# A two-layer decoder on eight cores: cross attention in two strips of 64 rows

### Which function is being tuned?

```python
# cross attention, H = 16 heads, HD = 8, 77 keys
q = heads(norm(x) @ Wq + bq)            # (16, tokens, 8)
k, v = heads(ctx @ Wk + bk), heads(ctx @ Wv + bv)
s = q @ k.T * HD ** -0.5                # layer 1: masked keys get -inf
x = x + merge(softmax(s) @ v) @ Wo + bo
# linear attention, in chunks of 64 tokens:
out[chunk n] = q[n] @ state[n - 1] + causal(q[n] @ k[n].T) @ v[n]
```

### Which lines change?

- A pair of banks is now one tile of two banks. The queries are projected in two calls of 128 rows (NP = 2) instead of four; a call holds two strips of 64 rows, and a strip holds two copies of one group's 32 features. In `q_shift` ScalarE writes the rounded queries to the lower 32 rows of each strip, and the shift rows come to its first 16 rows; in `q_both` VectorE writes the rounded queries to the upper 32 rows and what rounding lost to the lower 32.
- Every score is the sum of two matmuls of 64 rows, `k_high` times `q_both` and `k_low` times `q_shift`, for each strip.
- `cross_maxima` reduces two banks with one instruction; `copy_shift` is one call on ScalarE and one on VectorE for each half.
- The key products are made on GpSimd (`stack_keys`) instead of VectorE.
- The padding mask enters layer 1 by two more matmuls in each `maxima_scores`, and by a row of the low keys in `cross_scores`.
- `linear_values` takes chunks in pairs, even and odd alternating.
- The weight packs shrink, and all engines' lists of calls are ordered anew. The counts of the changed `keep_warm` lines sum to 61 before and 75 after.

```diff
-            def cross_queries(b, l, g):
-                act.wait_ge(xq_ps[b], NG * l + g + 1)
-                act.activation(q_stack[b][:, g, :], bank[b][g][:, 0:T], ACT.Identity, bias=w("b", f"bq{l}")[:, g:g + 1]
-                               ).then_inc(q_high[b], 1)
+            def cross_queries(b, l, p):
+                act.wait_ge(xq_ps[b], NP * l + p + 1)
+                act.activation(q_shift[b][:, p, :], bank[b][p][:, 0:T], ACT.Identity, bias=w("b", f"bq_low{l}")[:, p:p + 1],
+                               scale=w("b", "low_row")).then_inc(q_high[b], 1)
...
-            def cross_queries(b, l, g):
-                low = slice(WIN, 2 * WIN)
-                dve.wait_ge(q_high[b], NG * l + g + 1)
-                dve.scalar_tensor_tensor(q_stack[b][low, g, :], bank[b][g][low, 0:T], w("b", f"bq{l}")[low, g:g + 1],
-                                         q_stack[b][low, g, :].bitcast(F32), ALU.add, ALU.subtract
-                                         ).then_inc(q_low[b], 1)
-            def cross_maxima(b, l, c, g):
+            def cross_queries(b, l, p):
+                dve.wait_ge(q_high[b], NP * l + p + 1)
+                dve.scalar_tensor_tensor(q_both[b][:, p, :], bank[b][p][:, 0:T], w("b", f"bq{l}")[:, p:p + 1],
+                                         q_shift[b][:, p, :].bitcast(F32), ALU.add, ALU.subtract).then_inc(q_low[b], 1)
+            def cross_maxima(b, l, c, p):
...
-                dve.tensor_reduce(shift[b][:, c, g, 0:GH], bank[b][g][:, 0:GK].rearrange("p (h k) -> p h k", k=S2),
-                                  AX.X, ALU.max).then_inc(xa_max[b], 1)
+                dve.tensor_reduce(shift[b][:, c, :, 8 * p + 1:8 * p + 1 + GH],
+                                  two_banks[b][p][:, :, 0:GK].rearrange("p s (h k) -> p s h k", k=S2), AX.X, ALU.max
+                                  ).then_inc(xa_max[b], 1)
...
+            def stack_keys(l):
+                pool.wait_ge(pack_in["b"], 16)
+                pool.wait_ge(k_built[l], 3)
+                pool.tensor_tensor(k_high[l][:, :, :, :],
+                                   kx_high[l][:, :, :].bitcast(F32).unsqueeze(2).broadcast_to([P, NP, GH, S2]),
+                                   w("b", "high_of").unsqueeze(1).unsqueeze(3).broadcast_to([P, NP, GH, S2]), ALU.mult
+                                   ).then_inc(k_built[l], 1)
...
+            def maxima_scores(b, l, c, p):
...
+                if l:
+                    pe.wait_ge(mask_set, 5)
+                    pe.wait_ge(ones_set, 2)
+                    for s in range(2):
+                        pe.matmul(bank[b][2 * s + p][:, 0:GK], ones_b[strip(s), :],
+                                  mask_b[strip(s), :, :].rearrange("p h k -> p (h k)"), start=True, stop=False,
+                                  skip_group_check=True)
+                for s in range(2):
+                    pe.matmul(bank[b][2 * s + p][:, 0:GK], q_both[b][strip(s), p, tok(c)],
+                              k_high[l][strip(s), p, :, :].rearrange("p h k -> p (h k)"), start=not l, stop=False,
+                              skip_group_check=True)
+                for s in range(2):
+                    pe.matmul(bank[b][2 * s + p][:, 0:GK], q_shift[b][strip(s), p, tok(c)],
+                              k_low[l][strip(s), p, :, :].rearrange("p h k -> p (h k)"), start=False, stop=True,
+                              skip_group_check=True).then_inc(xa_ps[b], 1)
...
+            def cross_scores(b, l, r, strips):
...
+                for p in range(NP):
+                    for k, q in ((k_high, q_both), (k_low, q_shift)):
+                        for s in strips:
+                            mm = pe.matmul(halves(bank[b][1 + s])[0:hi - lo, p, :],
+                                           k[l][strip(s), p, :, :].rearrange("p h k -> p (h k)")[:, lo:hi],
+                                           q[b][strip(s), p, :], start=k is k_high, stop=k is k_low, skip_group_check=True)
+                            if p == NP - 1 and k is k_low:
+                                mm.then_inc(xs_ps[b], 1)
...
+            def linear_values(b, m):
...
+                pair = (2 * m, 2 * m + 1)
+                for n in pair:
...
                 for i in range(4):
                     for g in range(4):
                         h = 4 * g + i
+                        for n in pair:
+                            r = slice(CH * (n % 2), CH * (n % 2) + CH)
+                            mm = pe.matmul(bank[b][2 + n % 2][WIN * g:WIN * (g + 1), q_block(m, CH)], v_heads[b][r, m, h, :],
+                                           causal_p[b][r, m, CH * h:CH * (h + 1)],
+                                           start=((b, n) == (0, 0) and i == 0), stop=(i == 3), skip_group_check=True)
...
-            cross_scores(0, 0, 0, FIRST)
-            cross_scores(0, 0, 0, LAST)
+            cross_scores(0, 0, 0, BOTH)
...
-            cross_scores(1, 0, 2, FIRST)
-            cross_scores(1, 0, 2, LAST)
+            cross_scores(1, 0, 2, UPPER)
+            cross_scores(1, 0, 2, LOWER)
```

More of the change, by code:

```diff
@@ L47 @@
 NPAIR = NSTEP // 2
-SPLIT = 96
-STACK = SPLIT + GH
+NP = 2
+STRIP = P // 2
+SHIFTS = 16
 FF = 512
@@ L104, in sems @@
             return [sem(f"{name}_{b}") for b in range(NB)]
-        bank = [[ctx.enter_context(nc.psum_tensor(f"bank{b}{i}", [P, 512], F32)) for i in range(4)]
-                for b in range(NB)]
+        two_banks = [[ctx.enter_context(nc.psum_tensor(f"bank{b}{p}", [P, 2, 512], F32)) for p in range(2)] for b in range(NB)]
+        bank = [[two_banks[b][i % 2][:, i // 2, :] for i in range(4)] for b in range(NB)]
         packs = {}
@@ L246, in decoder_kernel @@
         gain_set = sem("gain_set")
[L248 to L251, removed]
+        (kx_done, k_built, q_high, q_low, xa_max, sT_done, sT_last, xexp_done, sums_done, xo_done) = (sems(n) for n in
+            ("kx_done", "k_built", "q_high", "q_low", "xa_max", "sT_done", "sT_last", "xexp_done", "sums_done", "xo_done"))
+        KX = (1, NP)
+        K_BUILT = 5
+        XA_PS = 2 * NP * NC + 1
         gelu_done = sems("gelu_done")
@@ L281, in decoder_kernel @@
         FIRST, LAST = (0, 1), (2, 3)
+        UPPER, LOWER, BOTH = (0,), (1,), (0, 1)
         NOW = slice(WIN, WIN + T)
@@ L292, in halves, with strip @@
             return t[:, 0:2 * T].rearrange("p (n t) -> p n t", n=2)
+        def strip(s):
+            return slice(STRIP * s, STRIP * (s + 1))
         def state_count(b, n):
@@ L823, in cross_setup_values @@
                                   w("b", "same_head").rearrange("p (r e) -> p r e", r=NR).unsqueeze(2)
-                                  .broadcast_to([P, NR, NG, WIN]), ALU.mult).then_inc(vx_done[l], 1)
+                                  .broadcast_to([P, NR, NG, WIN]), ALU.mult).then_inc(folded, 1)
             def cross_setup(l):
                 dve.wait_ge(pack_in["b"], 16)
-                dve.wait_ge(stack_set, 2 * l + 2)
                 dve.wait_ge(kx_done[l], KX[l])
[L831 to L840, removed]
+                dve.tensor_scalar(kx_high[l][:, :, :], kx[l][:, :, :], SCALE, None, ALU.mult).then_inc(k_built[l], 1)
+                dve.wait_ge(k_built[l], 1)
+                for s in range(2):
+                    low = slice(STRIP * s + WIN, STRIP * (s + 1))
+                    dve.scalar_tensor_tensor(kx_low[l][low, :, :], kx[l][low, :, :], SCALE, kx_high[l][low, :, :].bitcast(F32),
+                                             ALU.mult, ALU.subtract).then_inc(k_built[l], 1)
+                if l == 0:
                     dve.wait_ge(rows_in, 16)
@@ L844, in cross_setup @@
                                       ).then_inc(bv_added, 1)
[L845 to L849, removed]
-                                      w("b", "head_of").unsqueeze(1).unsqueeze(3).broadcast_to([P, 2, GH, S2]), ALU.mult
-                                      ).then_inc(vx_done[l], 1)
@@ L1319, in cross_setup_keys @@
                 keys = KV_BANKS[l][0]
[L1320 to L1333 removed]
+                for p in range(NP):
+                    mm = pe.matmul(keys[:, S2 * p:S2 * (p + 1)], w("b", f"wk{l}")[:, tok(p)], ctxT[:, 0:S2], start=True, stop=True)
+                if l == 0:
                     mm = pe.matmul(keys[:, BV_AT:BV_AT + P], w("b", "bv1"), w("b", "wo1"), start=True, stop=True)
@@ L1372, in transpose_shift @@
             def transpose_shift(b, l, c):
[L1373 to L1375 removed]
+                last = NP * (NC * l + NC - 1)
+                pe.wait_ge(xa_max[b], last + c + 1)
+                mm = pe.transpose(bank[b][0][:, tok(c)], shift[b][:, c, :, :].rearrange("p s i -> p (s i)"), ident)
                 if c == NC - 1:
@@ L1377, in transpose_shift @@
                     mm.then_inc(xa_ps[b], 1)
[L1379 removed]
+            def cross_scores(b, l, r, strips):
                 lo, hi = part(r)
[L1382 to L1394 removed]
+                for s in strips:
+                    if r:
+                        pe.wait_ge(xexp_done[b], NPAIR * l + 2 * r + s - 1)
```

(82 more changed lines are left out.)

436 lines of the change are left out of this document (181 added, 255 removed).

### Where does the old version spend its time?

The page is one execution under the profiler, slowest core; times in us unless marked ns, Lnnn a source line. Parts: engine busy times, 40 slices in busy tenths (PEclk is TensorE's granted clock), DMA queues, the critical chain, the costliest instruction groups (busy, mean ns, idle before and its releaser), DMA issues.

```text
span 137.9 us, 3432 instructions; the slowest of 8 cores (136.7 to 137.9 us)
## 1 busy us (share of the span) xinstructions
PE 131.8 (96%) x1377; PEld 89.5 (65%) x1377; DVE 88.3 (64%) x263; ACT 78.1 (57%) x180; POOL 15.7 (11%) x47
## 2 busy tenths in 40 slices
PE   5999999999999899999999999999999999999990
PEld 2376768768665665669896854885565755559790
DVE  0619999586489994516697869647599963343240
ACT  3136059087552968796979693013574979633250
POOL 7400000000204200020200446000220000000000
PEclk9999999999999999999999999999999999999999
DMA  4999992000000000000000000000000000000000
GB/s 111 154 294 302 370 328 104 7 5 0 2 0 5 0 0 0 5 0 0 0 5 2 0 0 5 0 5 5 0 0 0 0 5 0 0 0 0 5 2 21
DMA packets 2372, 6.00 MB, mean 44 GB/s; under 512 B 411, under 2 KB 948, under 8 KB 2228
## 3 DMA queue, kind: packets, MB, share of 16 engines
q1 hardware_dynamic: 2356, 5.78, 14.0%
HBM read 5.71 MB, written 0.07 MB: 42 GB/s over the span
## 4 chain that ended last, share of the span: by engine, by line
PE 78%; DVE 13%; ACT 4%; issue 2%; POOL 0%; DVEq 0%; ACTq 0%; POOLq 0%
PE bank L1191 12%; PE bank L1204 8%; PE bank L1391 5%; PE bank L1412 4%; PE bank L1400 4%; DVE shift L865 4%; PE bank L1497 3%; PE bank L1369 3%; PE bank L1263 3%; PE bank L1208 3%; DVE q_stack L857 3%; PE bank L1579 3%; PE bank L1278 3%; PE bank L1198 2%; PE bank L1493 2%
## 5 line engine op out<-in xcount | busy, mean ns | idle before, releaser
L1191 PE MATMUL bank<-zeros 128*128 128x512 bf16 x81 | 24.7, 415 | 1.4 <-POOL zeros L339 1.4
L1191 PEld LDWEIGHTS bank<-zeros 128*128 128x128 bf16 x81 | 8.2, 108 | 9.5 <-issue 4.0
L865 DVE TENSOR_REDUCE shift<-bank 128x4 f32<-128x308 f32 x32 | 13.0, 469 | 0.3
L416 ACT ACTIVATE lnv<-mv,eps 128x2 f32<-128x2 f32 x14 | 4.1, 294 | 15.6 <-DVE mv L735 15.6
L368 POOL TENSOR_TENSOR X<-X,rows 128x256 f32<-128x256 f32 x6 | 4.4, 730 | 70.6 <-DVE xn L739 70.6
L1369 PE MATMUL bank<-k_stack,q_stack 128*128 128x308 f32 x32 | 10.7, 379 | 0.4 <-DVE q_stack L857 0.4
L1391 PE MATMUL bank<-q_stack,k_stack 100*103 100x256 f32 (+1 forms) x48 | 10.6, 316 | 0.5 <-DVE q_stack L871 0.3
L482 ACT ACTIVATE q_stack<-bank,pack_b 128x256 fp32r<-128x256 f32 x16 | 7.3, 474 | 5.4 <-PE bank L1204 5.4
L739 DVE TENSOR_SCALAR xn<-X,mv,rstd 128x128 f32<-128x128 f32 x20 | 6.0, 342 | 6.3 <-ACT rstd L419 6.3
L1391 PEld LDWEIGHTS bank<-q_stack,k_stack 100*103 100x103 f32 (+1 forms) x48 | 6.8, 168 | 3.5 <-ACT probs L494 1.2
L1369 PEld LDWEIGHTS bank<-k_stack,q_stack 128*128 128x128 f32 x32 | 5.8, 189 | 4.6 <-DVE q_stack L857 3.1
(11 more groups left out here) (205 smaller groups left out, 270.8 us busy)
## 6 DMA issues: line engine op xcount, KB each, us to landing
pack_e<-in_pack_e SPq DMA_DIRECT2D x1, 1038.5 KB, 14.0
pack_b<-in_pack_b SPq DMA_DIRECT2D x1, 756.5 KB, 11.0
pack_b<-in_pack_b SPq DMA_DIRECT2D x1, 516.0 KB, 9.5
pack_c<-in_pack_c SPq DMA_DIRECT2D x1, 514.0 KB, 8.8
pack_d<-in_pack_d SPq DMA_DIRECT2D x1, 481.0 KB, 10.8
pack_a<-in_pack_a SPq DMA_DIRECT2D x1, 453.5 KB, 7.5
pack_a<-in_pack_a SPq DMA_DIRECT2D x1, 336.0 KB, 6.1
pack_m<-in_pack_m SPq DMA_DIRECT2D x1, 328.0 KB, 8.3
```

The lines of the kernel that those rows point to most:

```text
L865: dve.tensor_reduce(shift[b][:, c, g, 0:GH], bank[b][g][:, 0:GK].rearrange("p (h k) -> p h k", k=S2), AX.X, ALU.max).then_inc(xa_max[b], 1)
L1191: pe.matmul(target[:, :], zeros[:, 0:P], zeros[:, :], start=True, stop=True)
```

### How fast was the old version?

| | us |
|---|---|
| time, median of 3 runs (140.06 to 140.24) | 140.16 |
| profiled execution: its own time | 139.86 |
| its span (slowest of 8 cores; the others 136.7 to 137.7) | 137.9 |
| TensorE matmul busy | 131.8 (96%) |
| VectorE busy | 88.3 (64%) |
| ScalarE busy | 78.1 (57%) |
| GpSimd busy | 15.7 (11%) |
| of the chain that ended last: PE / DVE / ACT | 78% / 13% / 4% |
| of that chain: `keep_warm` (L1191) | 12% |

### Did it help?

New time over old: 0.9847, so faster.

The changed kernel ran in 0.9847 of the time of the kernel before, 95% interval 0.9814 to 0.9879: of 140.20 us on the same chip that is 138.05 us, 2.1 us less. A second measurement gave 0.9843 (0.9785 to 0.9902). Three of these eight executions are left out of the ratios: the profiled one of the first measurement (302.93 us, a filler matmul of 832 ns instead of 413), and two of 140.19 and 139.78 us, in which one core had a mean granted clock of 0.988 and 0.984. The first ratio so rests on two executions and the second on three (138.30, 138.19 and 136.87 us, a mean of 137.8).

A forecast was written before the change was run, and what follows sets the result against it. In cross attention VectorE was taken to set the pace ahead of the scores, TensorE behind them. Terms 0.3 - 0.2 + 0.7 + 0.2 gave 1.0 us off: 139.2 us, range 137.2 to 141.4.

The forecast's parts named there:

- linear values by chunk pairs: In linear values, 32 instructions take 0.58 us, 18 ns each, near the issuing cost whatever the strips; pairing gives 0.2 us.
- VectorE was taken to set the pace ahead of the scores: Cross attention ahead of scores: VectorE loses 3.5 us a layer, about half of it, 1.7 us, on the path.
- a two-bank maximum: Cross attention: sixteen maxima at 469 ns become eight at an estimated 0.79 us each, 7.5 to 6.3 us a layer.
- a correction: Query corrections in cross attention: four of eight, at 474 ns each, leave VectorE, 1.9 us a layer.
- Separate calls for the two strips: Cross attention scores, repeats 1 and 2: eight passes replace four, adding 2.0 us a layer, 1.4 where TensorE is full.
- What the masks cost: Cross attention, layer 1: masks add passes to the maxima, some 0.5 us on the path.
- cross attention was forecast at +0.3 and -0.2 us: Net of the cross attention terms: gains 0.3 us in layer 0 and loses 0.2 in layer 1.
- The keys on GpSimd and the smaller setup: Setups: 1.31 us of key products leave VectorE in each; with the smaller key setup, 0.7 us gained over both.
- The danger named: TensorE: if 3 us of fillers and 3.5 of passes miss waits, against 4 of saved projections, time ends near 142 us.

### Why was the prediction half right?

The direction was right, and the measured 138.05 us lies in the range of 137.2 to 141.4. The size was not: 1.0 us forecast, 2.1 measured. The main cause of the measured outcome is the linear attention stage: on the median core, linear values and the way from there to the next queries took 13.56 us before and 12.14 after, 1.42 of the 1.90 us that the stages lost. The forecast had put 0.2 us there. On the slowest core, which sets the time, halts of TensorE left 0.56 us of it (13.56 to 13.00), and 0.9 us came from the store of the output at the end (2.49 to 1.59 us), of which the forecast had nothing.

- **The step that failed: linear values by chunk pairs were taken to give 0.2 us, because 18 ns an instruction was read as the cost of issuing.** A pass took 12 ns in pairs: products in different 64 rows run side by side, 64 passes in 0.79 us, where 32 in one strip took 0.58. With the alternation alone taken back, the changed kernel went from 0.984 to 0.994 of the time before, 1.3 us (0.9 without three executions in which the slowest core had a mean clock of 0.988), and the stage to 8.05 us on all cores from 6.22 on cores without a halt. The chain of the kernel before had a warning: 32 passes of 256 columns on tiles of 32 rows by 64 columns took 1.05 us, where eight passes of full height take 1.92. The row of it (start us, us, what, L1476 being the causal products of the linear attention):

```profile
81.16 1.05 PE bank L1476 x32
```

- **The new order was not priced at all.** From the linear values to the queries of cross attention 1 the way fell from 6.11 to 5.32 us, and it stayed 5.32 with the alternation taken back; it was 6.33 with the pairs alone in the kernel before. So this 0.8 us is the order's. In this stretch the order also holds 11 fillers instead of 15, about 0.2 us each; whether these or the moved calls do it was not isolated. Pairs alone in the kernel before gave a ratio of 1.002, with a halt on every core, so that run does not show what they are worth there without halts.
- **VectorE was taken to set the pace ahead of the scores, worth 1.7 us a layer.** Its sizes were right (a two-bank maximum 797 ns against an estimate of 790, a correction 472), but the way to the first scores fell by 0.44 and 0.35 us only. With 1.0 us of reductions put back on VectorE the stages of one execution grew by 0.24. TensorE is full there with its own list, fillers included; VectorE's share, 11.12 of 14 us, is no proof of a pace. In these two stretches the changed kernel has 24 and 12 fillers where the kernel before had 17 and none, and no run took them out, so how short the stretches could be is open.
- **Separate calls for the two strips were taken to double the passes, 1.4 us in layer 0.** The stretch behind the scores grew by 0.21 us there and fell by 0.03 in layer 1: where ScalarE had freed both banks, eight passes took 0.66 us, four of full height 0.65 before. Where the lower strip's bank came free later it waited, and eight took 1.21. What the masks cost, taken at 0.5 us on the path of layer 1, was not isolated; the way to the scores fell by 0.35 us there and by 0.44 in layer 0, which has none. These errors and the one about VectorE cancel, which is luck: cross attention was forecast at +0.3 and -0.2 us, and its stages gave 0.2 (21.68 and 13.56 to 21.24 and 13.77) and 0.4 (20.58 to 20.20).
- **The keys on GpSimd and the smaller setup, 0.7 us.** The window stage grew by 0.36 us instead. GpSimd's products slow VectorE's two-operand work beside them by 1.3 us, nearly the 1.58 they would cost on VectorE; putting them back lengthened the stage by 0.24. The way through the second setup gave 0.14.
- **The end of the kernel was not looked at.** From the issue of the output's store to the end of the span the median fell from 2.18 to 1.60 us. It stayed at 1.60 or 1.61 in every variant of the changed kernel, and was 2.13 with the pairs alone in the kernel before. Before, a fetch of instructions runs beside the store; whether that is the cause was not tried.
- **The danger named, 14 more fillers and a time near 142 us, did not come.** TensorE's busy time fell by 1.9 us with them in it, and the two stretches that hold 19 more of them got shorter. Its sum was also short: 3 us of fillers and 3.5 of passes less 4 of projections is 2.5, which would be 142.7 us.

What the forecast lacked as a danger is what kept the gain down. Faster products run into the fetch of instructions: on four of eight cores in the profiled execution TensorE stood still for 1.2 to 1.7 us in the linear values, and three of the four are the slowest of all. A second brake is the clock: in two of eight executions one core had a mean granted clock of 0.984 or 0.988 and a span of 138.0 or 138.4 us (the ratios leave these out). With the block borders moved by 110 instructions the stage took 6.23 us on all cores, halts came up elsewhere, and the time stayed within the noise (0.983 against 0.984). The Trainium skill, Runtime: NRT & Kernel Launch, Instruction fetch mechanics, has blocks of 16 KiB or 256 instructions fetched while the current one runs; the trace agrees, with fetches of 16 KB and 256 records between borders. It also calls the fetch hidden by the pace of issue. Here it is not: 64 passes and their 64 weight loads went through in 0.79 us, and the halts are 256 instructions apart.

### What carries over to other kernels?

Price matmuls by the array rows they use, not by their place in the list: two strips of 64 rows overlapped here even when issued four passes after four (0.66 us for eight), if the banks of both were free, while 32 passes in a single strip took 0.58 us and 64 in two took 0.79. Whole chunks in turn, with products over 128 rows between them, did not overlap. Before making many small instructions faster, take the time between block borders of 256 instructions: two blocks of 3.6 and 3.8 us in a row made some cores stand still here, one of 3.87 us behind one of over 5 did not. An engine that is busy most of a stretch need not set its pace: check what its neighbour does in every gap. And when small differences count, compare both ends of the span too: here 0.58 us lay behind the last store's issue.

### What did the runs show of the hardware?

- A halt at one border brings the next: after 0.1 to 0.65 us at the first, 1.1 us followed at the second on all four cores so hit, since the fetch between began 2.5 us after the first border, on the other cores 0.7 to 1.1.
- The granted clock fell in mid-kernel in a variant of the change. With the chunks one after another instead of in pairs, on one core (136.4 us; per line the stretch, its length, busy us and instructions of PE, PEld, DVE, ACT and POOL, granted clock, DMA share, GB/s):

```profile
88.00:92.00 4.00, 4.00 (x129) 3.10 (x117) 1.85 (x8) 0.50 (x2) 0.00 (x0) 1.00 0.01 2
92.00:96.00 4.00, 4.00 (x46) 2.93 (x46) 1.72 (x7) 1.06 (x3) 0.00 (x0) 0.60 0.02 4
96.00:100.00 4.00, 4.00 (x20) 2.29 (x19) 2.58 (x11) 1.58 (x5) 0.72 (x1) 0.98 0.00 0
```

  From 92.8 us on it had the lower level, 1.2 GHz, for 3.4 us, right after the small products and with TensorE busy throughout, and the way from there to the next queries took 6.33 us instead of the 5.32 of the seven other cores. In other executions of this variant a core with a mean clock of 0.988 had a span of 138.2 us, where its fellows had 136; the changed kernel itself had such a core in two of eight executions (0.984 and 0.988), besides the one of 302.93 us with 0.66 on four cores, and with the maxima over one bank each six of ten had. No core of the kernel before fell under 0.993 in the 19 executions beside them; in one of ten others two cores had 0.81. What brings it about was not isolated.
- GpSimd and VectorE disturb each other. With two products of GpSimd beside them, one 128x256 product of two SBUF operands on VectorE took 0.76 us instead of 0.41, and four 2.63 instead of 1.66; GpSimd's own took 1.22 and 1.40 us, against 1.22 and 1.23 in the second setup.
